# Choosing which tokens to keep by a stepped threshold search in place of pair comparisons, with reordered stages, in a one-core transformer layer

## The diff under test

- Ranking. The score's bits are turned into an integer key of 24 high bits and 8 low bits (`split_keys`). The 768th largest key is searched in eight steps, six for the high part and two for the low part; each step tests 16 thresholds ("lanes"). One step is a comparison of 8 x 16 values a partition (`reach_lanes`, VectorE), eight one-column matmuls that count the keys at or over each threshold (`count_lanes`, TensorE), a small operation that turns the counts into a rise (`rise_lanes`, VectorE), and one to six small matmuls that add up the new thresholds on all partitions (`move_lanes`, TensorE). Equal keys are ranked at the end (`ties`, `rank_ties`, `drop`). The four sequences are four sets, interleaved in the orders. The pair comparisons and all that served them are gone.
- Values. v is no longer projected: the normalised tokens are multiplied with the keys into a matrix (`key_matrix`), which is then multiplied with Wv (`value_matrix`). The key norms scale k instead of v, on GpSimd for six units and on VectorE for two (`norm_keys`).
- Layout. A partition holds eight consecutive tokens of a sequence in place of every 128th, in loads and in stores.
- The biases enter by the last feature of the normalised tokens, which is set to one; `spread_bo` and the additions in the copies of hT go away.
- Who does what, and the orders of all engines: ScalarE normalises units 4 to 7 (before 3 and 7) and takes the y statistics of units 3 to 7 (before 0, 2, 7); x1 is VectorE's for all units.
- The buffers of exp_q, exp_k, k and their norms no longer rotate, and the assignment of the eight PSUM banks is new.

```diff
-LIFT = 0.125
+LANES = 16
+STEPS = tuple(LANES ** n for n in (5, 4, 3, 2, 1, 0)) + (LANES, 1)
+UPPER = 6
+BIAS_ROW, LANE_ROW = 32, 32
+BELOW = 2048
...
-    NORM1 = 'DDDADDDA'
-    ROOT_GROUPS = ((0,), (1,), (2, 3), (4, 5), (6, 7))
-    WIDE = (0, 1, 2, 3)
-    Y_STATS = 'ADADDDDA'
-    X1_BY = 'SGGGGGGG'
-    NORM3 = 'AAAAAAAA'
-    x_v = x.rearrange("b (t p) d -> b p t d", p=P)
-    out_v = out.rearrange("b (t p) d -> b p t d", p=P)
+    assert T == 2 * TH and L == T * P
+    NORM1 = "DDDDAAAA"
+    Y_STATS = "DDDAAAAA"
+    KEYS_BY = "PPPPDDPP"
+    X1_BY = "DDDDDDDD"
+    NORM3 = "LLLLLLLL"
+    RANK_SETS = ((0,), (1,), (2,), (3,))
+    ROOT_GROUPS = ((1,), (2,), (3,), (4, 5), (6, 7))
+    BUSY = 14
+    x_v = x.rearrange("b (p t) d -> b p t d", t=T)
+    out_v = out.rearrange("b (p t) d -> b p t d", t=T)
...
+        def lanes_of(s, i):
+            b0, nb, _, _ = of_set(s)
+            a = LANES * nb * (i >= UPPER)
+            return bank_of(("r", s))[:, a:a + LANES * nb]
+        def found_of(s, b, phase):
+            b0, nb, _, _ = of_set(s)
+            a = LANES * (nb * phase + b - b0)
+            return bank_of(("r", s))[:, a:a + 1]
+        def counts_of(s, i):
+            b0, nb, _, _ = of_set(s)
+            a = 2 * LANES * B + B * i
+            return bank_of(("r", s))[0:LANES, a:a + nb]
+        def ties_of(s):
+            b0, nb, _, _ = of_set(s)
+            a = 2 * LANES * B + B * len(STEPS)
+            return bank_of(("r", s))[:, a:a + T * nb]
...
+            def norm_keys(u):
+                a = TH * HEADS * (u % 2)
+                pool.wait_ge(rnorm_done, u // 2 + 1)
+                k = k_sb[:, u].rearrange("p t (h e) -> p (t h) e", e=DEPTH)
+                nc.gpsimd.tensor_tensor(k, k, k_rnorm[:, u // 2, a:a + TH * HEADS].unsqueeze(2)
+                                        .to_broadcast([P, TH * HEADS, DEPTH]), ALU.mult).then_inc(kn_pool, 1)
...
+            def copy_hk(b):
+                act.wait_ge(hk_full, b + 1)
+                nc.scalar.copy(hk_sb[:, b], bank_of(("M", b))[:, 0:P]).then_inc(hk_done, 1)
...
-            def copy_s_row(u):
...
-            def copy_sums(b, half):
...
-            def scale_v(u):
+            def norm_keys(u):
...
-            def compare(b, J, part):
...
-            def compare_own(b, half):
...
+            def split_keys(s):
+                b0, nb, c, _ = of_set(s)
+                dve.wait_ge(s_col_done, 4 * (b0 + nb))
+                bits = s_col[:, c].bitcast(I32)
+                nc.vector.tensor_scalar(sign9[:, c], bits, 31, 9, ALU.arith_shift_right, ALU.logical_shift_right)
+                nc.vector.tensor_scalar(high8[:, c], bits, 8, None, ALU.logical_shift_right)
+                link(nc.vector.tensor_scalar(low8[:, c], bits, 255, None, ALU.bitwise_and))
+                nc.vector.scalar_tensor_tensor(out=high[:, c], in0=sign9[:, c], scalar=1 << 23, in1=high8[:, c],
+                                               op0=ALU.bitwise_or, op1=ALU.bitwise_xor)
+                nc.vector.scalar_tensor_tensor(out=low[:, c], in0=sign9[:, c], scalar=255, in1=low8[:, c],
+                                               op0=ALU.bitwise_and, op1=ALU.bitwise_xor).then_inc(keys_set[s], 1)
+            def reach_lanes(s, i):
+                b0, nb, c, _ = of_set(s)
+                if i in (0, UPPER):
+                    dve.wait_ge(keys_set[s], 1 + (i >= UPPER))
+                dve.wait_ge(lanes_full[s], i + 1)
+                key = high if i < UPPER else low_key
+                shape = [P, nb, T, LANES]
+                nc.vector.tensor_tensor(
+                    reach[:, c, :].rearrange("p (b t) n -> p b t n", b=nb),
+                    key[:, c].rearrange("p (b t) -> p b t", b=nb).unsqueeze(3).to_broadcast(shape),
+                    lanes_of(s, i).rearrange("p (b n) -> p b n", b=nb).unsqueeze(2).to_broadcast(shape),
+                    ALU.is_ge).then_inc(reach_done[s], 1)
+            def rise_lanes(s, i):
+                b0, nb, _, l = of_set(s)
+                if i == 0:
+                    dve.wait_ge(rank_set, 2)
+                dve.wait_ge(count_full[s], i + 1)
+                nc.vector.tensor_scalar(rise[0:LANES, i, l].rearrange("p (b n) -> p b n", b=nb),
+                                        counts_of(s, i).unsqueeze(2).to_broadcast([LANES, nb, LANES]), KEEP - 0.5,
+                                        float(STEPS[i]), ALU.is_gt, ALU.mult).then_inc(rise_done[s], 1)
+            def low_keys(s):
+                b0, nb, c, _ = of_set(s)
+                dve.wait_ge(lanes_full[s], UPPER + 1)
+                for b in RANK_SETS[s]:
+                    last = nc.vector.tensor_scalar(above[:, T * b:T * b + T], high[:, T * b:T * b + T], found_of(s, b, 0),
+                                                   256.0, ALU.subtract, ALU.mult)
+                link(last)
+                nc.vector.tensor_tensor(low_key[:, c], above[:, c], low[:, c], ALU.add).then_inc(keys_set[s], 1)
+            def ties(s):
+                dve.wait_ge(lanes_full[s], len(STEPS) + 1)
+                for b in RANK_SETS[s]:
+                    t = slice(T * b, T * b + T)
+                    nc.vector.tensor_scalar(over[:, t], low_key[:, t], found_of(s, b, 1), None, ALU.is_gt, ALU.add,
+                                            accum_out=over_sum[:, b:b + 1])
+                    nc.vector.tensor_scalar(tied[:, t], low_key[:, t], found_of(s, b, 1), None, ALU.is_equal, ALU.add,
+                                            accum_out=tied_sum[:, b:b + 1])
+                    last = nc.vector.tensor_scalar(least[:, t], low_key[:, t], found_of(s, b, 1), None, ALU.is_ge)
+                last.then_inc(tie_set, 1)
+            def drop(s):
+                b0, nb, _, _ = of_set(s)
+                dve.wait_ge(tie_full, s + 1)
+                nc.vector.tensor_scalar(dropped[:, b0:b0 + nb].rearrange("p b t -> p (b t)"), ties_of(s),
+                                        KEEP - BELOW - 0.5, None, ALU.is_gt).then_inc(drop_done, 1)
...
-            def v_proj(u):
-                kv_proj(u, 2, ("v", u), v_full)
-            def attention_matrix(b):
-                pe.wait_ge(k_done, 2 * b + 2)
-                pe.wait_ge(v_done, 2 * b + 2)
+                    last = nc.tensor.matmul(o[:, t * P:(t + 1) * P], hT[:, u, t * P:(t + 1) * P], w_c[:, P:2 * P],
+                                            start=True, stop=True)
+                last.then_inc(k_full, 1)
+            def key_matrix(b):
+                for kn, n in keys_normed(b):
+                    pe.wait_ge(kn, n)
                 o = take(("M", b))
                 for t in range(T):
                     u = 2 * b + t // TH
-                    last = nc.tensor.matmul(o[:, 0:P], v_sb[:, u % KRING, t % TH], k_sb[:, u % KRING, t % TH],
+                    last = nc.tensor.matmul(o[:, 0:P], norm_sb[:, TH * u + t % TH], k_sb[:, u, t % TH],
                                             start=(t == 0), stop=(t == T - 1))
-                last.then_inc(vk_full, 1)
+                last.then_inc(hk_full, 1)
+            def value_matrix(b):
+                if b == 0:
+                    pe.wait_ge(wv_set, 1)
+                pe.wait_ge(hk_done, b + 1)
+                nc.tensor.matmul(bank_of(("M", b))[:, P:2 * P], w_c[:, 2 * P:3 * P], hk_sb[:, b], start=True,
+                                 stop=True).then_inc(vk_full, 1)
...
-            def score_rows(u):
...
-            def row_sums(b, half):
...
-            def rank_columns(b, half, o):
...
-            def rank_rows(b, half, o, full):
...
+            def start_lanes(s):
+                b0, nb, _, l = of_set(s)
+                pe.wait_ge(rank_set, 2)
+                take(("r", s))
+                nc.tensor.matmul(lanes_of(s, 0), mean16[:], start_rows[:, 0, l], start=True, stop=True)
+                nc.tensor.matmul(lanes_of(s, UPPER), mean16[:], start_rows[:, 1, l], start=True,
+                                 stop=True).then_inc(lanes_full[s], 1)
+            def count_lanes(s, i):
+                b0, nb, _, _ = of_set(s)
+                pe.wait_ge(reach_done[s], i + 1)
+                for b in RANK_SETS[s]:
+                    for t in range(T):
+                        last = nc.tensor.matmul(counts_of(s, i)[:, b - b0:b - b0 + 1], reach[:, T * b + t, :],
+                                                ones16[:, 0:1], start=(t == 0), stop=(t == T - 1))
+                last.then_inc(count_full[s], 1)
+            def move_lanes(s, i):
+                b0, nb, _, l = of_set(s)
+                pe.wait_ge(rise_done[s], i + 1)
+                first = UPPER if i >= UPPER else 0
+                for j in range(first, i + 1):
+                    last = nc.tensor.matmul(lanes_of(s, i), rise_by[0:LANE_ROW + 1, :], rise[0:LANE_ROW + 1, j, l],
+                                            start=(j == first), stop=(j == i))
+                last.then_inc(lanes_full[s], 1)
+            def rank_ties(s):
```

(173 more changed lines are left out.)

1008 lines of the change are left out of this document (464 added, 544 removed), and 22 rows, old and new, of the table BANK_USES.

## The program it belongs to

```python
# x: (4, 1024, 128); h = layernorm(x)
q = elu(h @ Wq + bq) + 1                       # per head, depth 8
k = elu(h @ Wk + bk) + 1
k = k / sqrt(sum(k * k, -1) + 1e-6)
v = h @ Wv + bv
attn = (q @ k^T) @ v                           # no softmax
y = h + attn @ Wo + bo
x1 = x + (y - mean(y)) / sqrt(var(y) + 1e-6) * gamma + beta
n = layernorm(x1)
scores = n @ w_router
_, top = top_k(scores, 768)                    # per sequence; of equal scores the first come first
ffn = n;  ffn[top] = gelu(n[top] @ w_block)
out = x1 + ffn
```

## The kernel as it stood

| what | value |
|---|---|
| measured, median of 3 | 97.45 us |
| profiled execution, span | 95.5 us |
| PE busy | 85.9 us (90%) |
| DVE busy | 85.3 us (89%) |
| ACT busy | 67.3 us (71%) |
| POOL busy | 61.5 us (64%) |
| mean granted TensorE clock | 0.979 |

### Profiler output for the unedited kernel

The page is one execution under the profiler, slowest core; times in us unless marked ns, Lnnn a source line. Parts: engine busy times, 40 slices in busy tenths (PEclk is TensorE's granted clock), DMA queues, the critical chain, the costliest instruction groups (busy, mean ns, idle before and its releaser), DMA issues.

```text
span 95.5 us, 2547 instructions
## 1 busy us (share of the span) xinstructions
PE 85.9 (90%) x870; PEld 74.5 (78%) x870; DVE 85.3 (89%) x252; ACT 67.3 (71%) x174; POOL 61.5 (64%) x114
## 2 busy tenths in 40 slices
PE   4997899899999999999999999999879999999500
PEld 1344559797979996997799999999779997969400
DVE  4328999999999999999999999999999999999750
ACT  5004299897997775668593788759988969698900
POOL 5154189999990185760975799998999898402400
PEclk9999999999999999999999999999999999999965
DMA  1999799999989970000000000000000006104386
GB/s 34 262 297 302 181 288 293 283 173 130 147 97 134 140 93 0 0 0 0 0 7 0 0 0 3 0 0 7 0 0 7 0 3 190 37 0 117 110 253 186
DMA packets 18114, 9.01 MB, mean 94 GB/s; under 512 B 819, under 2 KB 18102, under 8 KB 18102
## 3 DMA queue, kind: packets, MB, share of 16 engines
q1 hardware_dynamic: 12704, 6.23, 24.2%
q0 software_dynamic: 4160, 2.10, 19.9%
q10 hardware_dynamic: 1238, 0.53, 1.9%
HBM read 4.66 MB, written 2.10 MB: 71 GB/s over the span
## 4 chain that ended last, share of the span: by engine, by line
PE 48%; DVE 21%; POOL 12%; issue 5%; DMA 5%; ACT 2%; ACTq 2%; DVEq 1%
PE bank L1129 10%; PE bank L1204 6%; PE bank L1145 6%; PE bank L1120 5%; DMA x_sb<-in_L_attn_x_dram 5%; PE bank L1165 5%; PE bank L1164 5%; DVE norm_sb L722 4%; DVE bn L713 4%; POOL r L361 3%; DVE x_sb L874 3%; POOL x_sb L376 3%; DVE beats L856 2%; PE bank L1183 2%; PE bank L1224 2%
## 5 line engine op out<-in xcount | busy, mean ns | idle before, releaser
L1129 PE MATMUL bank<-w_c,hT 128*128 128x128 f32 x120 | 15.3, 276 | 0.0
L1129 PEld LDWEIGHTS bank<-w_c,hT 128*128 128x128 f32 x120 | 14.3, 192 | 0.9 <-ACT hT L466 0.7
L376 POOL TENSOR_TENSOR x_sb<-x_sb,xb_sb 128x512 f32<-128x512 f32 x8 | 10.5, 1324 | 5.7 <-ACT x_sb L537 5.4
L544 ACT ACTIVATE norm_sb<-xb_sb,shift,gain 128x128 f32<-128x128 f32 x32 | 13.1, 487 | 0.0
L1165 PE MATMUL bank<-back,hT 128*128 128x128 f32 x64 | 12.4, 275 | 0.0
L1164 PE MATMUL bank<-M_sb,qT 128*128 128x128 f32 x64 | 12.4, 275 | 0.0
L843 DVE TENSOR_SCALAR beats<-s_row,s_col 128x896 bf16<-128x896 f32 (+6 forms) x28 | 12.0, 477 | 0.0
L537 ACT ACTIVATE x_sb<-bank,r 128x128 f32<-128x128 f32 x32 | 9.4, 375 | 3.0 <-DVE s_col L823 2.9
L856 DVE SCALAR_TENSOR_TENSOR beats<-s_row,s_col,later 128x128 bf16<-128x128 f32 x32 | 10.0, 371 | 0.0
L1165 PEld LDWEIGHTS bank<-back,hT 128*128 128x128 f32 x64 | 9.7, 192 | 0.0
L1164 PEld LDWEIGHTS bank<-M_sb,qT 128*128 128x128 f32 x64 | 9.7, 192 | 0.0
(11 more groups left out here) (117 smaller groups left out, 212.7 us busy)
## 6 DMA issues: line engine op xcount, KB each, us to landing
xb_sb<-in_L_attn_x_dram SPq DMA_DIRECT2D x4, 512.0 KB, 6.8
xb_sb<-beta_sb POOLq DMA_DIRECT2D x4, 512.0 KB, 7.2
out_dram<-x_sb SPq DMA_DIRECT2D x7, 256.0 KB, 2.3
x_sb<-in_L_attn_x_dram SPq DMA_DIRECT2D x6, 256.0 KB, 5.7
x_sb<-in_L_attn_x_dram SPq DMA_DIRECT2D x2, 128.0 KB, 2.9
x_sb<-in_L_attn_x_dram ACTq DMA_DIRECT2D x1, 256.0 KB, 4.7
out_dram<-x_sb SPq DMA_DIRECT2D x1, 128.0 KB, 3.1
out_dram<-x_sb ACTq DMA_DIRECT2D x1, 128.0 KB, 3.1
```

Source lines behind the costliest of these rows:

```text
L376: nc.gpsimd.tensor_tensor(x_sb[:, a:a + TH], x_sb[:, a:a + TH], xb_sb[:, a:a + TH], ALU.add).then_inc(gelu_sums, 1)
L544: last = nc.scalar.activation(norm_sb[:, t], xb_sb[:, t], ACT.Identity, bias=shift3[:, t:t + 1], scale=gain3[:, t:t + 1])
L1129: last = nc.tensor.matmul(o[:, t * P:(t + 1) * P], hT[:, u, t * P:(t + 1) * P], w_c[:, vector * P:(vector + 1) * P], start=True, stop=True)
```

## Forecast, written ahead of the run

VectorE, busy 85.3 of 95.5 us, was taken as the bound. Last scores at 66, 18 behind them and 3.5 to the end made 87.5 of span; 2 above it, 89.5, less a little: 89 us, range 84.5 to 94.5.

## Timing with the edit

The edit saved 4.0% of the run time.

The kernel after took 93.72 us (median of 4 runs, 93.03 to 94.24), the kernel before 97.45 us; the ratio is 0.9596, 95% interval 0.9554 to 0.9638. It is faster by 3.7 us (3.9 by the ratio), where 8.5 were forecast. In what follows, a kernel's ratio to the kernel before, measured on the same chip, is turned into time by 97.45 us, and "faster" and "slower" by so many us compare two such times. Some executions are over 1.5% slower than the fastest of their kernel; the medians count them and the ratios leave them out.

A forecast was written before the change was run, and what follows sets the result against it.

The forecast's parts named there:

- half a us for the layout: Loads and stores: longer runs take a little off 89.5 us, giving the predicted 89 us.
- the tail: From the last scores to the last merge: about 17 us of VectorE work, counted as 18 us with gaps.
- VectorE bounds the kernel: Where the change acts, VectorE, busy 85.3 of 95.5 us, is the limit; its work falls by about 10 us, to 75.
- TensorE no longer limits: TensorE loses v, score transposes and 144 row sums; 256 count matmuls at 25 ns add 6.5 us, so it no longer limits.
- The forecast's term for the front: Up to the last scores: near 62 us by VectorE's work, kept to 64 to 68; 66 in the sum.
- The passes through GpSimd: Before the last scores: passes between engines and GpSimd's longer list (key scalings) keep them at 64 to 68 us, not 62.
- the price of a step of the search: Last sequence's search: eight steps, each 0.28 + 0.35 + 0.15 + 0.25 and four handoffs, about 1.2 us, 10 us in all.
- The way to the other side: Chains keep the last scores at 81 us and serial steps take 1.6 us each: 102 us; chance of slower 0.07.

The follow-up runs named there:

- GpSimd's order mended: Kernel after without its ranking, with GpSimd's last gains and shifts set ahead of its additions of x1 (units 1 to 7): 86.34 us, ratio 0.8835.

## Looking back

### Why the forecast had the direction right and the gain more than twice too large

- What happened. The last scores come 12.3 us earlier (81.1 to 68.8 us), the stretch from there to the last merge is 9.1 us longer (10.9 to 20.0), the final store 0.6 us shorter: 3.8 us of span, 3.7 measured. The forecast had 15 earlier, 7 longer and half a us for the layout.
- The main cause of the gain is that v is gone, as a load of TensorE first and of VectorE second; the main cause of its being small is that the tail, VectorE's small operations above all, grows by 9.1 us. With 6.2 us of f32 matmuls added to TensorE the kernel after took 5.8 us more, with 5.4 us of work added to VectorE 3.1, and with both 7.7, which makes it 3.8% slower than the kernel before; the last scores then come at 77.1 us, so that the two loads are worth 8.2 of the 12.3 us. These are loads of v's size, not v put back, so the share is near and not exact. The other 4.1 us are the exchange of the rankings, the new orders and the new division of work together; these were not tested one by one.
- "VectorE bounds the kernel" was the first step that failed. It was read from a busy share (85.3 of 95.5 us). The row of TensorE beside it, 85.9 us, was as full. Taking 4.9 us (the multiplication by gamma) from VectorE in the kernel before gave 0.6 us; taking 7.2 us (the second matmul of y) from TensorE gave 0; taking the whole ranking out, which relieves both, gave 9.3 us, but 22 us of comparisons fewer moved its last scores by 4 us. Work taken from one of two full engines gained next to nothing there.
- "TensorE no longer limits" was the second. The sum priced the small count matmuls (25 ns each in the trace of before, 35 in that of after) and left the f32 matmuls without a price: each 128 x 128 one takes 0.22 us, and with them TensorE was busy 39.95 of the 40 us from 20 to 60. That it is the main hold is shown by the added loads, 0.95 us of delay of the last scores for each us on TensorE against 0.5 for VectorE. The forecast's term for the front came out 2.8 us too small (66 us, measured 68.8). TensorE alone does not account for all of that: without the second matmul of y, 7.2 us less of its work, the last scores came only 1.1 us earlier, and the chain of that run goes through the transfer that adds beta to x, which lands at 44.7 us and which x1 waits for (taking that transfer away was not tested). The search itself costs the front 3.0 us (without ranking the last scores come at 65.8). How the 2.8 us divide is open.
- The passes through GpSimd, which the forecast gave as a reason to stay above 62 us, did not show as a hold of the kernel as it stands: 13 us less of GpSimd's powers moved the last scores by nothing. Its key scalings, 6.4 us, were not tested.
- The tail: the price of a step of the search held, 1.2 us forecast and 1.2 measured when the last sequence searched alone. That VectorE's queue and not this chain sets the tail was forecast too. It agrees with the runs: a step less in each search gave nothing beyond the uncertainty, while three searches less gave 6.7 us, 3.1 of them in the tail. What failed was the size, 18 us forecast and 20.0 measured: VectorE was busy for 19.3 of the 20 us from 69 to 89, and 3.2 of these were four small operations held up by GpSimd's additions (0.57, 1.24, 0.91 and 1.18 us, where they take 0.17, 0.17, 0.23 and 0.17 alone), for which the forecast had no term. With one operand of three of them in PSUM these took 0.55 us in place of 3.33 and the kernel 1.7 us less (0.9423 against 0.9596 of the kernel before); the fourth, left in SBUF, stayed at 0.56. The Trainium skill, "SBUF — State Buffer", section "Who interferes with whom", says that VectorE and GpSimd share a port pair, that a `tensor_scalar` between SBUF tiles can take it, that an operation with two SBUF inputs contends with a GpSimd one that reads SBUF, and that where VectorE takes the whole pair, the engine that comes second "fully blocks". This trace agrees: 1.24, 0.91 and 1.18 us, each until a GpSimd operation ends, and 0.15, 0.23 and 0.17 with one side in PSUM.
- The sum: 2.8 us in the front and 2.0 in the tail, less 0.1 that the store gave beyond the half us taken off for the layout, are the 4.7 us between 89 and 93.7. The measured median stood 2 us above the profiled span before and after, as the forecast had it.
- Where the rest of the expected gain lies: behind other holds. The sum let everything but VectorE follow the last scores for free. Without any ranking the kernel after takes 87.6 us and the kernel before 88.4, although the scores stand 11.3 us earlier in the first: GpSimd's additions of x1 and the shifts behind them, and ScalarE's norm sums that wait for the shifts, need some 17.5 us from the last scores to the last merge. Against this floor the search adds 6.3 us (7.4 with GpSimd's order mended), the comparisons added 9.3. Counted so, the new ranking is worth 2 to 3 us and all the rest of the change 0.9. This does not contradict the 7.7 us of v's loads: without ranking other work holds the end whether the scores come early or late, with the search behind them early scores pay.
- The layout, for which the forecast took off half a us, gave 0.8 us within overlapping intervals, and by the trace it lies in the final store (2.9 us, with the old layout 3.9).
- The way to the other side that the forecast named (scores at 81 us, steps of 1.6 us, 102 us in all) did not come: a step did take 1.75 us, but the scores came early.

### What to carry to other kernels

Before giving a gain to the work taken from the busiest engine, look for a second one that is full in the same stretch, price its large instructions as well as the new small ones, and let the gain be no more than what that engine allows. Then ask what else runs between the new, earlier point and the end. To find what holds a stretch, add a load to one engine at a time: taking away gave 1.6, 0.1 and 1.0 us here and left the theories undecided, adding gave 5.8 and 3.1 us and told them apart. Where taking away gives little, read the chain of that run: here it named the transfer that lay just behind. A VectorE operation of eight elements a partition that takes 0.9 to 1.2 us beside a GpSimd addition, and 0.2 elsewhere, is waiting, not working; moving its output, or one input, to PSUM was enough.

### What the runs showed of the hardware that was not expected

A 128 x 4 power on GpSimd takes 1.01 us, nearly as long as an addition of 128 x 512 there (1.27); a 128 x 4 multiplication in its place takes 0.20. `copy_predicated` on VectorE is held up by GpSimd too: 0.73 us alone, 1.45 beside the last addition. With matmuls of zeros between the small counts TensorE was busy for the whole of 60 to 70 us, and its granted clock fell to 1.2 GHz at the end of that stretch all the same. It stayed there through 75 to 85 us, busy for 10.0 of the 10 us. No run here shows what would have raised it again.
